# A graph attention layer in one pass over the keys: six chunks of key blocks in place of five, with x loaded and summed piece by piece

## What was changed

The chunks become 8, 8, 8, 12, 12 and 16 blocks. Pieces of x are asked for ahead of the block after which they are scored (`SCORE_AFTER` is made from `X_PIECES`), which is later than before for most; exponents, spreads, merges and the mean of x move accordingly. GpSimd adds x in 15 additions of one piece (four blocks) in place of seven of eight blocks, and so has one halving step less at the end. The names of the accumulator sets follow the now even number of chunks. At the start TensorE does seven warming products instead of five.

```diff
--- before.py
+++ after.py
@@ -12,16 +12,17 @@
 HQ = NQ // 2
 T = NQ // P
 NB = N // P
-CHUNKS = [T, 8, 12, 20, 16]
+CHUNKS = [T, 8, 8, 12, 12, 16]
 START = [sum(CHUNKS[:c]) for c in range(len(CHUNKS))]
 END = [START[c] + CHUNKS[c] for c in range(len(CHUNKS))]
 NC = len(CHUNKS)
 
 
 X_PIECES = [(0, 0, 4, -1), (0, 4, 8, -1), (1, 0, 4, 4), (1, 4, 8, 5)]
-X_PIECES += [(2, 4 * k, 4 * k + 4, (8, 10, 11)[k]) for k in range(3)]
-X_PIECES += [(3, 4 * k, 4 * k + 4, (15, 17, 18, 20, 21)[k]) for k in range(5)]
-X_PIECES += [(4, 4 * k, 4 * k + 4, (34, 36, 38, 40)[k]) for k in range(4)]
+X_PIECES += [(2, 0, 4, 11), (2, 4, 8, 13)]
+X_PIECES += [(3, 4 * k, 4 * k + 4, (17, 20, 21)[k]) for k in range(3)]
+X_PIECES += [(4, 4 * k, 4 * k + 4, (28, 31, 33)[k]) for k in range(3)]
+X_PIECES += [(5, 4 * k, 4 * k + 4, (40, 42, 44, 45)[k]) for k in range(4)]
 DOT_SLOTS = 4
 MERGE_LAG = 4
 ADJ_SLOTS = 12
@@ -39,7 +40,7 @@
 
 LAST_PLACE = [(0, 0), (0, 1), (1, 0), (1, 1), (0, 0), (0, 1), (1, 0), (2, 0)]
 NU = len(UNITS)
-WARM = (5, 2, 4)
+WARM = (7, 2, 4)
 SLOPE = 0.8
 OPEN = 2.0 ** 96
 FLOOR = -82.0
@@ -50,16 +51,15 @@
 TINY = 2.0 ** -100
 
 
-SCORE_AFTER = {4: [2], 5: [3], 8: [4], 10: [5], 11: [6], 16: [7], 18: [8], 19: [9], 21: [10], 22: [11],
-               36: [12], 38: [13], 40: [14], 42: [15]}
-ARGS_AFTER = {6: 1, 14: 2, 25: 3, 45: 4}
-X_MEAN_AFTER = 50
-BASE_AFTER = 53
+SCORE_AFTER = {piece[3]: [k] for k, piece in enumerate(X_PIECES) if piece[0] > 0}
+ARGS_AFTER = {7: 1, 15: 2, 23: 3, 35: 4, 47: 5}
+
+SUM_AFTER = {1: 6, 2: 8, 3: 9, 4: 12, 5: 14, 6: 18, 7: 22, 8: 24, 9: 29, 10: 32, 11: 34, 12: 41, 13: 43, 14: 46, 15: 48}
+X_MEAN_AFTER = 51
+BASE_AFTER = 54
 MERGE_AFTER = {END[c] + MERGE_LAG - 1: c for c in range(1, NC - 1)}
 
-SUM_AFTER = {1: 12, 2: 23, 3: 26, 4: 28, 5: 30, 6: 43, 7: 46}
-
-SPREAD_AFTER = {5: 1, 12: 2, 23: 3, 43: 4}
+SPREAD_AFTER = {5: 1, 13: 2, 21: 3, 33: 4, 45: 5}
 
 EXP_AFTER = {START[c] - 1: c for c in range(1, NC)}
 X_LESS1_AFTER = 50
@@ -125,7 +125,7 @@
         mask = sb("mask", [P, MASK_SLOTS, NQ], BF16)
         wts = sb("wts", [P, W_SLOTS, NQ])
 
-        x_acc = sb("x_acc", [P, T, D])
+        x_acc = sb("x_acc", [P, 4, D])
         x_sum = sb("x_sum", [P, D])
         x_mean = sb("x_mean", [P, E])
 
@@ -154,12 +154,12 @@
         r = r_ps[:, :, :].rearrange("p h q -> p (h q)")
         acc_set = [acc_a if (NC - 1 - c) % 2 == 0 else acc_b for c in range(NC)]
 
-        k_key_ps = acc_a[:, 0, 0:D]
-        k_qry_ps = acc_a[:, 1, 0:P]
-        warm_ps = acc_a[:, 2, 0:P]
-        xt_ps = [acc_b[:, half, :] for half in range(2)]
-
-        spread_ps = [acc_b[:, 2, 0:P]] + [acc_set[c][:, 2, 0:P] for c in range(1, NC)]
+        k_key_ps = acc_set[0][:, 0, 0:D]
+        k_qry_ps = acc_set[0][:, 1, 0:P]
+        warm_ps = acc_set[0][:, 2, 0:P]
+        xt_ps = [acc_set[1][:, half, :] for half in range(2)]
+
+        spread_ps = [acc_set[1][:, 2, 0:P]] + [acc_set[c][:, 2, 0:P] for c in range(1, NC)]
         x_mean_ps = acc_a[:, 2, 0:D]
 
         st_ps = [bank[:, 0:2 * P].rearrange("p (t d) -> p t d", d=P) for bank in (acc_a[:, 2, :], r_ps[:, 0, :])]
@@ -206,7 +206,7 @@
         s_re = sem("r_exponentials_ready")
         s_r = sem("r_ready")
         s_z = sem("blocks_of_z_ready")
-        s_xa = sem("eighths_of_x_summed")
+        s_xa = sem("additions_of_x_pieces")
         s_mask_half = sem("first_halves_of_masks_ready")
         s_mask = sem("masks_ready")
         s_wts_half = sem("first_halves_of_weight_blocks_ready")
@@ -284,19 +284,21 @@
             nc.gpsimd.memset(x_mean[:, D:E], TINY)
             nc.gpsimd.memset(eps[:, :], EPS).then_inc(s_const, 1)
 
-            for k in range(1, NB // T):
-                for piece in (0, 1) if k == 1 else ():
-                    pool.wait_ge(s_x[piece], 16)
-                for piece in (2 * k, 2 * k + 1):
-                    pool.wait_ge(s_x[piece], 16)
+            def rows_of(k):
+                c, lo, hi, _ = X_PIECES[k]
+                return x_all[:, START[c] + lo:START[c] + hi, :]
+
+            for k in range(1, len(X_PIECES)):
+                if k == 1:
+                    pool.wait_ge(s_x[0], 16)
+                pool.wait_ge(s_x[k], 16)
                 if k >= 2:
                     pool.wait_ge(s_xa, k - 1)
 
                 pool.wait_ge(s_wts, SUM_AFTER[k] + 1)
-                nc.gpsimd.tensor_tensor(x_acc[:, :, :], x_all[:, 0:T, :] if k == 1 else x_acc[:, :, :],
-                                        x_all[:, k * T:k * T + T, :], ALU.add).then_inc(s_xa, 1)
-            pool.wait_ge(s_xa, NB // T - 1)
-            after(nc.gpsimd.tensor_tensor(x_acc[:, 0:4, :], x_acc[:, 0:4, :], x_acc[:, 4:8, :], ALU.add))
+                nc.gpsimd.tensor_tensor(x_acc[:, :, :], rows_of(0) if k == 1 else x_acc[:, :, :], rows_of(k),
+                                        ALU.add).then_inc(s_xa, 1)
+            pool.wait_ge(s_xa, len(X_PIECES) - 1)
             after(nc.gpsimd.tensor_tensor(x_acc[:, 0:2, :], x_acc[:, 0:2, :], x_acc[:, 2:4, :], ALU.add))
             nc.gpsimd.tensor_tensor(x_sum[:, :], x_acc[:, 0, :], x_acc[:, 1, :], ALU.add).then_inc(s_xs, 1)
```

## The computation

```python
def reference(x, adj, L0_gnn_W, L0_gnn_a):      # x 8192x128 f32, adj 8192x8192 int32, W 128x128, a 256
    def _L0_gnn_ref(h, adj, W, a):
        Fout = W.shape[1]
        Wh = h @ W
        a1, a2 = (a[:Fout], a[Fout:])
        s_key = Wh @ a1
        s_qry = Wh @ a2
        e = jax.nn.leaky_relu(s_qry[:, None] + s_key[None, :], negative_slope=0.2)
        scores = jnp.where(adj > 0, e, jnp.float32(-1000000000.0))
        attention = jax.nn.softmax(scores, axis=1)
        h_prime = attention @ Wh
        return jax.nn.elu(h_prime)

    x = _layernorm(x + _L0_gnn_ref(x, adj, L0_gnn_W, L0_gnn_a), axis=-1)
    return x
```

## Where the time went without the edit

| engine | busy us | share of the span | instructions |
|---|---|---|---|
| TensorE matmul (PE) | 132.3 | 90% | 1098 |
| TensorE weight load (PEld) | 127.4 | 87% | 1098 |
| VectorE (DVE) | 118.5 | 81% | 296 |
| ScalarE (ACT) | 98.8 | 67% | 177 |
| GpSimd (POOL) | 20.0 | 14% | 19 |

### Profiler output for the unedited kernel

How to read it: one execution, slowest core, us unless ns; L and a number is a source line. 1 busy time by engine, 2 the same in 40 slices (tenths; PEclk the granted TensorE clock), 3 DMA queues, 4 the chain that set the end, 5 groups by cost and what they waited for, 6 DMA issues and landing times.

```text
span 147.0 us, 3079 instructions; the slowest of 8 cores (145.6 to 147.0 us)
## 1 busy us (share of the span) xinstructions
PE 132.3 (90%) x1098; PEld 127.4 (87%) x1098; DVE 118.5 (81%) x296; ACT 98.8 (67%) x177; POOL 20.0 (14%) x19
## 2 busy tenths in 40 slices
PE   6898999998998869999999999999999999996630
PEld 6858998997997759999999998999999999995620
DVE  0679897989784999896776987998979999966582
ACT  3169486679675566986676568879999965422562
POOL 2000000002400000657600000065700000000000
PEclk9999999999999999999999999999999999999996
DMA  5899999999999999999999999999999981000112
GB/s 115 200 293 325 349 315 284 353 332 315 325 343 299 325 294 329 351 310 327 314 333 337 328 294 301 314 329 334 351 307 328 348 293 59 0 0 0 40 36 71
DMA packets 12543, 38.61 MB, mean 263 GB/s; under 512 B 1392, under 2 KB 2288, under 8 KB 12528
## 3 DMA queue, kind: packets, MB, share of 16 engines
q1 hardware_dynamic: 12384, 38.15, 80.9%
q10 hardware_dynamic: 144, 0.26, 0.6%
HBM read 37.88 MB, written 0.52 MB: 261 GB/s over the span
## 4 chain that ended last, share of the span: by engine, by line
DMA 49%; PE 29%; SPq 9%; DVE 6%; issue 3%; ACT 3%; DVEq 0%; ACTq 0%
DMA adj<-adjT 49%; PE acc_b L675 18%; PE acc_a L675 10%; SPq L249 4%; SPq L262 4%; DVE stats L593 1%; ACT mask L320 1%; DVE x_all L569 1%; DVE wts L465 1%; ACT ln_var L389 1%; DVE x_all L586 1%; PE acc_a L744 1%; DVE x_all L578 1%; DVE x_all L567 0%; ACT rstd L391 0%
## 5 line engine op out<-in xcount | busy, mean ns | idle before, releaser
L320 ACT ACTIVATE mask<-adj 128x1024 bf16<-128x1024 int32 (+1 forms) x64 | 66.4, 1040 | 27.2 <-DMA adj<-adjT 26.7
L465 DVE SCALAR_TENSOR_TENSOR wts<-r_ps,u,mask 128x1024 f32<-128x1024 f32 (+1 forms) x50 | 61.0, 1238 | 12.4 <-ACT mask L320 12.0
L675 PE MATMUL acc_b<-z_all,wts 128*128 128x129 f32 x576 | 67.9, 276 | 1.0 <-DVE wts L465 0.9
L675 PEld LDWEIGHTS acc_b<-z_all,wts 128*128 128x128 f32 x576 | 65.7, 192 | 2.4 <-issue 2.2
L675 PE MATMUL acc_a<-z_all,wts 128*128 128x129 f32 x448 | 52.8, 277 | 3.6 <-DVE wts L465 2.1
L675 PEld LDWEIGHTS acc_a<-z_all,wts 128*128 128x128 f32 x448 | 51.1, 192 | 4.9 <-issue 4.6
L337 ACT ACTIVATE z_all<-x_all,z_all 128x128 f32<-128x128 f32 x64 | 24.0, 387 | 0.0
L473 DVE SCALAR_TENSOR_TENSOR wts<-r_ps,u,mask 128x512 f32<-128x512 f32 x32 | 21.7, 744 | 1.9 <-ACT mask L320 1.6
L296 POOL TENSOR_TENSOR x_acc<-x_acc,x_all 128x1024 f32<-128x1024 f32 x6 | 14.2, 2370 | 50.7 <-DVE wts L465 50.5
L441 DVE SCALAR_TENSOR_TENSOR dot<-x_all,k_key 128x128 f32<-128x128 f32 x64 | 14.7, 287 | 0.0
L296 POOL TENSOR_TENSOR x_acc<-x_all 128x1024 f32<-128x1024 f32 x1 | 2.4, 2427 | 34.2 <-DVE wts L465 34.2
(11 more groups left out here) (68 smaller groups left out, 56.1 us busy)
## 6 DMA issues: line engine op xcount, KB each, us to landing
adj<-adjT SPq DMA_DIRECT2D x64, 512.0 KB, 17.7
x_all<-x SPq DMA_DIRECT2D x15, 256.0 KB, 17.5
out<-x_all SPq DMA_DIRECT2D x3, 128.0 KB, 1.9
x_all<-x ACTq DMA_DIRECT2D x1, 256.0 KB, 3.5
out<-x_all SPq DMA_DIRECT2D x2, 64.0 KB, 1.6
wa_t<-WTa SPq DMA_DIRECT2D x1, 65.0 KB, 3.3
w_in<-W SPq DMA_DIRECT2D x1, 64.0 KB, 19.0
```

Source lines behind the costliest of these rows:

```text
L320: return nc.scalar.activation(mask[:, i % MASK_SLOTS, lo:hi], adj[:, i % ADJ_SLOTS, lo:hi], ACT.Relu, scale=OPEN)
L465: return nc.vector.scalar_tensor_tensor(out=wts[:, i % W_SLOTS, lo:hi], in0=r[:, lo:hi], scalar=u[:, i:i + 1], in1=mask[:, i % MASK_SLOTS, ...
L675: return nc.tensor.matmul(acc(c, t), lhs, z_all[:, j, :], start=j == START[c] and place(c, t)[2] == 0, stop=j == END[c] - 1, skip_group_ch ...
```

## Forecast, written ahead of the run

The prediction took TensorE to bound the tail, with a shortage of data ahead of it. From 148.85 us it took 2.5 us for sooner loads and added 1.3 us for new waits: 147.6 us, range 145.7 to 149.6 us.

## Timing with the edit

Slower: a run takes 0.92% more time than it did.

The change takes 150.43 us where the kernel before takes 149.16 us beside it: ratio 1.0092, 95% interval 1.0065 to 1.0118. The profiled execution took 151.03 us, with a span of 149.2 us.

The account below looks back on a forecast made before the run.

Parts of the forecast that it names:

- Late loads make TensorE about 2.5 us early at block 20: Blocks 18 and 20: two and three fewer pieces of x ahead, loads 1.6 to 2.4 us sooner, TensorE about 2.5 us early.
- the 3.6 us: TensorE's waits before blocks 18 (1.21 us) and 20 (1.34 us) and smaller gaps: all that late loads can give back.
- Near block 40 it keeps about 2 us: Near block 40, with again three pieces of x fewer ahead, TensorE still keeps about 2 us of its lead.
- The lead of VectorE over TensorE shrinks to almost nothing at block 48: Last chunk boundary: exponents moved to after block 47 and done ahead of mask 48 leave VectorE almost no lead over TensorE.
- The tail is bound by TensorE: Kernel's tail: TensorE runs almost without a gap from about 54 us and so sets the time there.
- new waits of TensorE: From the last chunk boundary, TensorE gets 1 to 1.5 us of added waiting; the sum takes 1.3 us.
- ScalarE needs 1.82 us for a pair of blocks, TensorE 1.79: After block 48: one mask and two scalings take ScalarE 1.82 us against 1.79, so VectorE's lead stays lost before block 56.
- The warming products cost nothing: Kernel start: the two added warming products fit into the wait for the weights.
- The strongest way to the other side: Tight boundaries at 24, 36 and 48 stall TensorE about 1 us each, merges 1.5 us more, ending at 150 us.

## Afterwards

### Why the prediction was wrong

**The main cause.** The change makes the exponents of the last chunk after block 47 in place of 45. In the trace, mean of eight cores and counted from the first product, they are ready at 90.2 us in place of 87.0 us, and VectorE's first weights of block 48 start at 91.6 us in place of 89.8 us. From there to the projection it takes 27.45 us on every core in the change and 27.66 us before, so the end moves with that start: the projection begins 1.6 us later, and the kernel takes 0.9% or 1.3 us more. With the boundaries moved about two blocks earlier, the six chunks and the piecewise sums kept, the loss was gone (149.17 us beside 150.46 us for the change and 149.05 us for the kernel before; that kernel also asks for x two blocks sooner, but its load of block 48 lands no earlier). With five chunks and boundaries as late as in the change, it stayed whole (150.55 us). So it is the lateness, not the sixth chunk.

**"Late loads make TensorE about 2.5 us early at block 20": about right in size, in part for another reason.** On the mean of eight cores TensorE was 2.96 us early at block 20 and 2.25 us early at block 24. The loads came sooner than forecast: ahead of block 18 the new order asks for three pieces fewer, not two, and the loads of blocks 18 and 20 landed 2.9 and 3.4 us sooner, not 1.6 to 2.4. But of the 3.6 us that the prediction put down to loads, the 1.34 us before block 20 were VectorE's: it is the same wait on all eight cores, behind the scores of two pieces and a merge. It went because the change scores no piece after blocks 18 and 19. With the scores back there and the six chunks kept, TensorE stood still for 1.1 us ahead of block 20 again.

**"Near block 40 it keeps about 2 us": mis-sized.** The prediction kept back the price of late exponents for the last boundary alone. The chain from exponents through three exponentials and a mask to the first weights is the same at each boundary, and TensorE waited 0.81 us ahead of block 24 and 0.92 us ahead of block 36 as well (core 2). At block 40 TensorE was 1.13 us early, mean of eight cores. The sum did not even use the 2 us but the 2.5 us of block 20.

**"The lead of VectorE over TensorE shrinks to almost nothing at block 48": right in its cause.** ScalarE stood still for 2.54 us waiting for exponents, with the mask of block 48 behind them in its order. The mask started at 103.51 us, right after the last exponential, though its load had landed 2.2 us before (core 2). The Trainium skill says in PSUM — Partial Sum Buffer, Engine vs sequencer instructions, that the queues of ScalarE, VectorE and GpSimd are strictly first in, first out; the trace agrees, with that start of the mask. Moving the mask ahead of the exponentials shortened the interval from exponents to first weights from 1.43 to 0.50 us, and the time went from 148.51 to 147.62 us on one chip (the intervals of the two ratios still overlap).

**"The tail is bound by TensorE", so that gains and new waits of TensorE add up to 147.6 us: this is the step that failed.** TensorE is full in the tail of the kernel before, but a second row of work beside it is almost as long. From the mask of block 48 to that of step 51 it is ScalarE that has no gap (5.54 us in the change; before 5.54 to 6.03 us, with short waits for loads on some cores), with VectorE waiting 1.07 us for the mask of step 51 in both kernels. From the weights of step 51 on it is VectorE: on the slowest core it has no gap from 110.13 to 131.37 us in the change (pairs of weights, the merge (1.3 us), the mean of x (1.6 us), the first sums, more weights) and from 107.98 to 129.22 us before. In the change this row, from the start of the mask of block 48 to the projection, takes 28.53 us on every core; before it took 28.77 us on average. So however early TensorE had come to block 48, an earlier projection than about 0.2 us was not to be had from it, while a mask that starts later is paid nearly in full. The prediction subtracted 2.5 us for a gain upstream, of which about 0.2 us could reach the end, and added 1.3 us for new waits of TensorE, where the mask of block 48 started 1.8 us later (90.51 in place of 88.70 us).

**And that start had nothing to win.** All 16 pieces of x have to be asked for before block 48, in either order, so its load lands at the same time: 88.64 us before and 88.55 us in the change, mean of eight cores. In the kernel before the mask started on average 0.06 us after it. The prediction read that the first weights wait for the mask, and did not ask what the mask waits for. Asking later for x could bring blocks 18 to 40 sooner, and not block 48. In the kernel with six chunks and earlier boundaries the load landed at 88.96 us and the mask started at 89.00 us. That is why undoing the lateness gave a tie and no gain.

**"ScalarE needs 1.82 us for a pair of blocks, TensorE 1.79": mis-sized.** The sum of the mean durations, 1.04 + 2 x 0.39, counts overlap twice. The masks in the timeline follow each other at 103.51, 105.04 and 106.57 us, so a pair takes 1.53 us. That is less than TensorE's 1.79 us but more than the 1.32 us that VectorE needs for the weights, so ScalarE did set the pace of the weights up to step 51, together with the activation of 0.95 us that subtracts 1 from x between the masks of steps 50 and 51. The prediction did not count that activation. It stands in the row that sets the end, in both kernels; no run moved it.

**"The warming products cost nothing": no sign against it.** Block 0 starts at 11.66 us, mean of eight cores, against 11.71. No run changed them alone.

**The strongest way to the other side**, waits of about 1 us at each of the boundaries at 24, 36 and 48 and a merge that comes on top, named 150 us, and the waits were there: 0.81, 0.92 and 0.89 us on core 2, then 0.40 us behind block 51 and 0.63 us near the end. That its number came so near was partly luck. It added up TensorE's waits at three boundaries, but only the last one reached the end: at block 45 ScalarE stood waiting for a load again, on all eight cores (0.57 to 1.69 us), whatever TensorE had lost ahead of blocks 24 and 36. The range, which ended at 149.6 us, was too narrow on that side.

### What to carry to other kernels

Follow a gain to the place that sets the end before it is counted. Here a step that all loads must precede (the last chunk's first block) took it back whatever the order of the loads was. Where two or three engines are nearly full in one stretch, follow the row of each through it and see which would be the limit once the others are early: the slack between them (here 0.2 us) is all that a gain on one can bring. When a small step on which a whole chain hangs is moved later, count the chain in the order of each engine's queue, at every place where it occurs, and keep a block or two of slack, since anything that holds that step goes straight to the end. And before a wait is put down to loads, compare it on all cores: here the one that was 1.34 us on each of the eight came from the order of VectorE's work.

### What the runs showed of the hardware

VectorE can be held by GpSimd until an instruction of GpSimd ends. GpSimd's additions of x read and write SBUF. With one of them beside it, the subtraction of two greatest scores (f_arg, one column, 0.16 us by itself) took 1.11 and 2.31 us, a score product of two operands in SBUF 1.36 us in place of 0.29, and the exponents of 16 blocks (b_arg, one operand in SBUF and a scalar from SBUF) 1.30 us in place of 0.23; each ended within 0.2 us of the addition. The weights of one block, with one operand in PSUM and one in SBUF, kept their 1.28 us in every kernel, beside an addition or not. In the changed kernel with x summed in seven additions of eight blocks in place of 15 of four, this lifted TensorE's waits at two boundaries to 2.96 and 4.11 us and the time to 1.075 of the kernel before, part of it on cores whose granted clock fell behind the first of these waits (on the slowest core from 1.00 to 0.77 on average from 60 to 75 us). The Trainium skill, SBUF — State Buffer, SBUF: two separate sides, describes the port pair that VectorE and GpSimd share as an exclusive lock that is held for a whole instruction, also by a VectorE operation with two SBUF inputs; the traces agree, with the numbers just given for the subtraction and the score product. So a sum that looks free on an idle engine has to be placed away from scores and exponents, and moved with them.
